# Second stage of a three-stage Perceiver-style block: order of key transfers, split first feed-forward chunk, rank products and partial sums

## The chip, the core and the metric

The kernel runs on one core of a Trainium2 chip (trn2). The core has five engines that run their own instruction lists and wait for each other by semaphores: PE (TensorE, matrix products; PEld is its weight load), DVE (VectorE), ACT (ScalarE), POOL (GpSimd) and SP, which here only issues DMA transfers. The metric is device time in microseconds (us); lower is better. A time is that of one whole execution.

## What is computed

The inputs are x (16 sequences of 128 tokens, 512 wide) and a context of 2048 rows for each sequence. Three residual steps follow each other; the change lies in the second and in the first part of the third.

```python
x = x + xattn(layernorm(x), ctx_1024, ...)          # stage 1: attention over the context, W_l
# self attention: 16 heads of 32; queries and keys from all of the 128 tokens of a sequence
q, k, v = (proj(Wq), proj(Wk), proj(Wv))
attn = softmax(q @ k^T / sqrt(512));  x = x + attn @ v
# feed-forward on h = layernorm(x), 2048 tokens
scores = softmax(h @ Wg);  weights, indices = top_k(scores, 4)      # 32 experts
pos = rank of a pair (token, expert) among the pairs of that expert, in token order; kept if pos < 1024
y[tok] += weight * swiglu(h[tok], W1[e], W3[e], W2[e])              # routed experts
z = swiglu(h, Ws1, Ws3, Ws2)                                        # shared part, 512 -> 512 -> 512
x = x + (y + z)
```

## The kernel before

Three functions run one behind the other with a barrier between them: `cross_attention` (stage 1), `self_attention_and_routing` (L806, stage 2: self attention, router, ranks, shared feed-forward) and `experts` (L1654, stage 3: gathers each expert's tokens by the table `pair_of_slot`, and adds to the output). All larger products are made in split form: an operand is held as a high and a low part, and `product` (L79) issues three matmuls (high by high, high by low, low by high; L81 to L83), so one product over 512 columns is three instructions of 128x512.

Stage 2 takes the 16 sequences in four groups of four (`G` = 4 samples; a sample j is one sequence of 128 tokens), in a loop of three rounds and a last one without a successor. In a group PE runs this list (`step`, L1584):

- projections of keys, values and queries of all four samples (`project_k`, `project_v`, `project_q`), and the first sample's scores;
- for each sample j (a pass): transposes of its probabilities (`turn_probs`, four quarters q of four heads), the next sample's scores (`score`), and mixing with the values (`mix`, 16 heads, one product of 33 columns for each). ACT makes the exponentials (`exps`) and copies transposed probabilities out of PSUM (`probsT_out`); DVE takes maxima (`maximum`), divides and adds the mixed values (`mix_out`) and makes the second layer norm (`moments`, `normed`, with POOL's `inverse_spread` for the root);
- the transposes of the normed sample (`turn_normed`), whose high half ACT copies (`normed_high`) and whose low half DVE subtracts (`normed_low`). In the passes the transposes of sample j - 1 stand in pass j; those of the last sample stand behind all passes;
- the router's logits (`gate_logits`, 12 products over all 512 tokens of the group), four chunks of the shared feed-forward (`shared_up`, 24 products for each chunk), between them the transposes of the logits (`turn_logits`) and the rank products (`rank_pairs`);
- two transposes of the next group's norms, and for each sample the sum over the four chunks (`shared_down`, 12 products), with the other two transposes between.

For scores, the keys of a sample are spread into a block-diagonal form by eight transfers on SP's queue (`spread_keys`, L984; four of high and four of low parts). There are two such buffers, `spread[0]` and `spread[1]`; the second is the memory of `hT_hi`, `hT_lo`, in which the shared feed-forward later keeps its inner values. Samples 2 and 3 reuse them, and so wait until samples 0 and 1 are scored. SP's queue also holds the stores of the normed samples (`normed_rows`), the load of the next group's x, and the stores of the sums (`out`, L1012), in the order in which `step` (L999) writes them; a wait in it holds all behind it.

DVE's list behind the attention (L1422 on) is: `shared_inner` of chunk 0, `choose` (top 4 of 32, one-hot, `taken`: how often each token takes each expert), `shared_inner` of chunk 1, the norm of the next group's first sample, `place` (ranks, slots, weights), `shared_inner` of chunk 2, the second norm, `shared_inner` of chunk 3, then norms, low halves and `shared_out` in turn. `shared_inner` c waits for ACT's gate (`shared_gate`) and that for PE's chunk c. When `place` is done, POOL sends 16 indirect transfers that scatter the pairs into `pair_of_slot`. Stage 3 begins when all engines have passed the barrier.

The lines that the text speaks of: L996 key transfers, L1009 stores of normed samples, L1088 ACT's copies, L1127 exponentials, L1284 to L1289 mixing on DVE, L1468 transposes of normed samples, L1522 of probabilities, L1533 mixing products, L1556 to L1559 rank products, L1165 gate, L1378 to L1380 inner values, L1074 scatters.

## Time and profile before

| | |
|---|---|
| median of 3 runs | 1768.58 us (1760.51 to 1772.11) |
| profiled execution, its own time | 1773.39 us |
| its span (first to last instruction) | 1771.6 us |
| PE busy | 1554.1 us, 88% of the span |
| PE weight loads busy | 1246.1 us, 70% |
| DVE busy | 1092.5 us, 62% |
| ACT busy | 919.2 us, 52% |
| POOL busy | 485.2 us, 27% |
| mean granted clock of TensorE | 0.918 of full speed |

The span is cut by the profile into instructions with start and length. Stage 2 runs from about 672 to 1283 us, one group of it from one line of projections to the next in about 143.4 us. Busy time of PE is no measure of its speed: matmuls overlap, and at the lower of its two clock levels (1.2 and 2.4 GHz) the same work is busy for twice as long. So the clock is read beside it. In a timeline row, the bracket at the end is the time for which the engine stood idle before the instruction, and what it was that ended the wait. A row with x4 is four instructions merged. The text counts "us in" from the time at which ACT can start the first gate of a group (950.21 in the group whose rows are shown).

### The profile page before, as it was taken

The numbers are of one execution on the slowest core, as the hardware profiler recorded it, in microseconds if no ns is written. First come the engines' busy times: TensorE is split into PE (matmuls) and PEld (weight loads), VectorE is DVE, ScalarE is ACT, GpSimd is POOL, SyncE is SP. The second block draws the span as 40 slices with busy tenths as digits, with TensorE's granted clock in tenths as the row PEclk, the third lists the DMA queues.
The fourth block names the chain that finished last, engine by engine and source line by source line (L and its number), as shares of the span: only waits on it lengthen the run. The fifth ranks groups of instructions, "written<-read, shape, count | busy, mean of one in ns | idle before, by whom it ended". The sixth has DMA issues, their size and how long they took to land. (4 is left out here: it accounts for less than half of the span.)

```text
span 1771.6 us, 25670 instructions
## 1 busy us (share of the span) xinstructions
PE 1554.1 (88%) x7228; PEld 1246.1 (70%) x7228; DVE 1092.5 (62%) x1667; ACT 919.2 (52%) x1590; POOL 485.2 (27%) x424
## 2 busy tenths in 40 slices
PE   3899999999999993979988987997769999999764
PEld 3677777877777772766776776776657877777553
DVE  5788788788888853455344344433356777777654
ACT  5676777676767742341251152242036666666553
POOL 0111221111112202000400400310326666666442
PEclk8899999999999995978978988987879999999877
DMA  7766666766666634210111111010078999999866
GB/s 242 246 232 227 216 217 227 240 235 228 231 222 211 226 124 159 83 60 7 42 36 36 48 36 36 32 40 25 26 270 243 254 270 260 273 251 274 248 206 193
DMA packets 101759, 298.14 MB, mean 168 GB/s; under 512 B 16881, under 2 KB 34290, under 8 KB 94546
## 3 DMA queue, kind: packets, MB, share of 16 engines
q1 hardware_dynamic: 81714, 255.06, 42.2%
q0 software_dynamic: 20000, 42.55, 11.3%
q8 instruction: 19, 0.31, 0.1%
q14 instruction: 26, 0.21, 0.0%
HBM read 254.77 MB, written 34.41 MB: 163 GB/s over the span
## 5 line engine op out<-in xcount | busy, mean ns | idle before, releaser
L506 DVE TENSOR_TENSOR xa_ctx_lo<-xa_raw,xa_ctx_hi 128x1024 fp32r<-128x1024 f32 x256 | 338.2, 1347 | 59.5 <-ACT xa_ctx_hi L358 58.7
L358 ACT ACTIVATE xa_ctx_hi<-xa_raw 128x1024 fp32r<-128x1024 f32 x256 | 265.6, 1059 | 136.4 <-DMA xa_raw<-ctx_cols 62.1
L1990 DVE TENSOR_TENSOR ex_w_lo<-ex_w_raw,ex_w_hi 128x1024 fp32r<-128x1024 f32 (+1 forms) x96 | 169.6, 1769 | 85.6 <-ACT ex_w_hi L1861 83.8
L81 PE MATMUL ex_up<-ex_w_hi,ex_xT_hi 128*128 128x512 f32 x320 | 141.8, 443 | 37.1 <-DVE ex_w_lo L1990 34.6
L1861 ACT ACTIVATE ex_w_hi<-ex_w_raw 128x1024 fp32r<-128x1024 f32 (+1 forms) x96 | 143.3, 1496 | 45.6 <-DMA ex_w_raw<-W_expert 45.6
L1810 POOL DMA_INDIRECT out<-ex_y,ex_near_pair x64 | 135.0, 2109 | 113.0 <-ACT ex_y L1895 50.8
L82 PE MATMUL ex_up<-ex_w_lo,ex_xT_hi 128*128 128x512 f32 x320 | 133.8, 418 | 0.0
L83 PE MATMUL ex_up<-ex_w_hi,ex_xT_lo 128*128 128x512 f32 x320 | 133.5, 417 | 0.0
L308 POOL TENSOR_TENSOR xa_var_eps<-xa_mean_var,xa_eps_pow 128x1 f32<-128x1 f32 x16 | 3.0, 190 | 469.4 <-DVE xa_mean_var L525 469.4
L1046 POOL TENSOR_TENSOR sa_var_eps<-sa_mean_var,sa_eps_pow 128x1 f32<-128x1 f32 x32 | 6.1, 190 | 418.5 <-DVE sa_mean_var L1236 418.5
L81 PE MATMUL xa_scores<-xa_ctx_hi,xa_cw_hi 128*128 128x512 f32 x256 | 102.8, 402 | 7.2 <-DVE xa_cw_lo L506 7.2
L81 PE MATMUL xa_summed<-xa_ctx_hi,xa_probsT_hi 128*128 128x512 f32 x256 | 107.2, 419 | 0.3
L81 PEld LDWEIGHTS ex_up<-ex_w_hi,ex_xT_hi 128*128 128x128 f32 x320 | 65.0, 203 | 52.4 <-issue 40.2
L82 PE MATMUL xa_summed<-xa_ctx_lo,xa_probsT_hi 128*128 128x512 f32 x256 | 101.1, 395 | 0.0
L83 PE MATMUL xa_summed<-xa_ctx_hi,xa_probsT_lo 128*128 128x512 f32 x256 | 101.1, 395 | 0.0
L82 PE MATMUL xa_scores<-xa_ctx_lo,xa_cw_hi 128*128 128x512 f32 x256 | 100.9, 394 | 0.0
L83 PE MATMUL xa_scores<-xa_ctx_hi,xa_cw_lo 128*128 128x512 f32 x256 | 100.5, 393 | 0.0
L1127 ACT ACTIVATE sa_probs<-sa_scores,sa_neg_max 128x128 f32<-128x128 f32 x256 | 73.4, 381 | 37.9 <-DVE sa_neg_max L1259 37.9
L1990 DVE TENSOR_TENSOR ex_xT_lo<-ex_turn,ex_xT_hi 128x512 fp32r<-128x512 f32 x81 | 55.6, 686 | 58.5 <-ACT ex_xT_hi L1861 58.5
L1259 DVE TENSOR_REDUCE sa_neg_max<-sa_scores 128x4 f32<-128x512 f32 x64 | 43.7, 688 | 66.3 <-PE sa_scores L83 65.4
L1533 PEld LDWEIGHTS sa_work<-sa_v,sa_probsT 128*128 128x128 f32 x512 | 77.2, 231 | 10.5 <-ACT sa_probsT L1088 8.6
L1807 POOL DMA_INDIRECT ex_xg<-normed_rows,ex_near_pair x64 | 75.9, 1186 | 22.1 <-issue 18.9
(300 smaller groups left out, 3918.6 us busy)
## 6 DMA issues: line engine op xcount, KB each, us to landing
ex_w_raw<-W_expert SPq DMA_DIRECT2D x50, 1536.0 KB, 9.1
xa_raw<-ctx_cols SPq DMA_DIRECT2D x128, 512.0 KB, 4.5
xa_raw<-ctx_rows SPq DMA_DIRECT2D x128, 512.0 KB, 4.4
out<-sa_acc SPq DMA_DIRECT2D x18, 256.0 KB, 2.0
xa_x_in<-x SPq DMA_DIRECT2D x16, 256.0 KB, 5.4
xa_raw<-W_lT SPq DMA_DIRECT2D x8, 512.0 KB, 4.6
x_rows<-xa_x SPq DMA_DIRECT2D x16, 256.0 KB, 5.2
normed_rows<-sa_xn_second SPq DMA_DIRECT2D x16, 256.0 KB, 2.0
```

Of the source, the lines that this page charges most:

```text
L81: nc.tensor.matmul(out, sh, mh, start=first, stop=False)
L82: nc.tensor.matmul(out, sh, ml, start=False, stop=False)
L83: return nc.tensor.matmul(out, sl, mh, start=False, stop=last)
L358: return nc.scalar.activation(out, src, ACT.Copy)
L506: return V.tensor_tensor(out, raw, hi.bitcast(F32), ALU.subtract)
L1127: last = nc.scalar.activation(probs[:, h, :], S[:, c, r * P:(r + 1) * P], ACT.Exp, bias=neg_max[:, h:h + 1])
L1259: V.tensor_reduce(neg_max[:, 4 * c:4 * c + 4], S[:, c, :].rearrange("p (r n) -> p r n", n=P), AX.X, ALU.max, negate=True).then_inc(max_don ...
L1533: last = nc.tensor.matmul(work[h // 8][:, (h % 8) * VW:(h % 8 + 1) * VW], probsT[:, h, :], v[:, j, h, :], start=True, stop=True)
L1807: pool.indirect_dma_start(xg[:, u, :], None, normed, bass.IndirectOffsetOnAxis(ap=pairs, axis=0)).then_inc(gathered[u], 16)
L1810: pool.indirect_dma_start(out, bass.IndirectOffsetOnAxis(ap=pairs, axis=0), y[:, u, :], None, compute_op=ALU.add).then_inc(added, 16)
L1861: return nc.scalar.activation(out, src, ACT.Copy)
L1990: return V.tensor_tensor(out, raw, hi.bitcast(F32), ALU.subtract)
```

## The change

The change has six parts, all in stage 2.

1. `spread_keys` for all four samples stands ahead of the stores of normed samples in SP's list.
2. ACT: the last quarter of the first sample's exponentials stands behind two copies of transposed probabilities.
3. `mixed_done` counts half samples, and `mix_out` waits for each half of the heads by itself. From the third sample on, `turn_normed` stands between the two last mixing groups, and `turn_probs` waits for the low half that was in the same PSUM bank only.
4. The first feed-forward chunk and the router's logits are made in two parts by columns: the first three samples (384 columns) ahead of the transposes of the last sample, the last sample (128 columns) behind them.
5. Ranks: DVE adds up the counts (`earlier`: what was counted before sample j) in `choose`, with one copy and four additions, and `rank_pairs` makes one product with `before` over all four samples and one with `ones`, instead of 14 small ones. It stands one half chunk later. `place` loses its own reduction and addition.
6. The sums over chunks 0 to 2 of the first two samples are made before the fourth chunk's values are waited for; its own product follows, and the transposes of the next group's third and fourth sample behind these.

```diff
-        R_SHIFTED, R_TAKEN, R_RANKED, ROUTE_STEPS = 11, 13, 16, 32
+        R_SHIFTED, R_TAKEN, R_RANKED, ROUTE_STEPS = 11, 17, 20, 35
...
             def step(g, more):
-                spread_keys(g, 0)
-                spread_keys(g, 1)
                 for j in range(G):
-                    if j + 2 < G:
-                        spread_keys(g, j + 2)
+                    spread_keys(g, j)
+                for j in range(G):
                     if more and j == G - 1:
...
                 exps(g, 0, 2)
-                exps(g, 0, 3)
                 for j in range(G):
                     probsT_out(g, j, 0)
                     probsT_out(g, j, 1)
+                    if j == 0:
+                        exps(g, 0, 3)
...
             def mix_out(g, j):
-                dve.wait_ge(mixed_done.sem, mixed_done.value(g, j + 1))
                 k0 = 6 * j
                 for w in range(2):
+                    dve.wait_ge(mixed_done.sem, mixed_done.value(g, 2 * j + w + 1))
...
+                V.tensor_copy(earlier[:, 0, :], counted[:]).then_inc(route_steps.sem, 1)
+                for j in range(G):
+                    dve.wait_ge(route_steps.sem, route_steps.value(g, 14 + j))
+                    V.tensor_tensor(earlier[:, j + 1, :] if j + 1 < G else counted[:], earlier[:, j, :], taken[:, j, :], ALU.add).then_inc(route_steps.sem, 1)
...
-                V.tensor_reduce(group_taken[:], taken[:].rearrange("p j e -> p e j"), AX.X, ALU.add).then_inc(route_steps.sem, 1)
-                dve.wait_ge(route_steps.sem, route_steps.value(g, 17))
-                V.tensor_tensor(counted[:], counted[:], group_taken[:], ALU.add).then_inc(route_steps.sem, 1)
...
-                if q == 0:
-                    pe.wait_ge(xnT_lo_done.sem, xnT_lo_done.value(g, G if j == 0 else G + max(0, j - 1)))
+                if j == 0 and q == 0:
+                    pe.wait_ge(xnT_lo_done.sem, xnT_lo_done.value(g, G))
+                elif j >= 2 and q == j % 2:
+
+                    pe.wait_ge(xnT_lo_done.sem, xnT_lo_done.value(g, G + j - 1))
...
-                for j in range(G):
-                    out = work[1][:, j * E:(j + 1) * E]
-                    nc.tensor.matmul(out, before[:], taken[:, j, :], start=True, stop=False)
-                    for i in range(j):
-                        nc.tensor.matmul(out, ones[:], taken[:, i, :], start=False, stop=False)
-                    last = nc.tensor.matmul(out, ones[:], counted[:], start=False, stop=True)
-                last.then_inc(ranks_done.sem, 1)
+                out = work[1][:, 0:G * E]
+                nc.tensor.matmul(out, before[:], taken[:].rearrange("p j e -> p (j e)"), start=True, stop=False)
+                nc.tensor.matmul(out, ones[:], earlier[:].rearrange("p j e -> p (j e)"), start=False, stop=True).then_inc(ranks_done.sem, 1)
...
-                    if j:
+                    if j == 1:
+                        turn_normed(g, G)
+                    mix(g, j, 2)
+                    if j >= 2:
                         turn_normed(g, G + j - 1)
-                    mix(g, j, 2)
                     mix(g, j, 3)
+
+                pe.wait_ge(xnT_lo_done.sem, xnT_lo_done.value(g, 2 * G - 1))
+                pe.wait_ge(w_lo, NW + 1)
+                shared_up(g, 0, 0, first_tokens)
+                shared_up(g, 0, 1, first_tokens)
+                gate_logits(g, first_tokens)
                 turn_normed(g, 2 * G - 1)
                 pe.wait_ge(xnT_lo_done.sem, xnT_lo_done.value(g, 2 * G))
-                pe.wait_ge(w_lo, NW + 1)
-                gate_logits(g)
-                shared_up(g, 0)
+                gate_logits(g, last_tokens)
+                shared_up(g, 0, 0, last_tokens)
+                shared_up(g, 0, 1, last_tokens)
                 turn_logits(g)
-                shared_up(g, 1)
+                shared_up(g, 1, 0)
+                shared_up(g, 1, 1)
+                shared_up(g, 2, 0)
                 rank_pairs(g)
-                shared_up(g, 2)
-                shared_up(g, 3)
+                shared_up(g, 2, 1)
+                shared_up(g, 3, 0)
+                shared_up(g, 3, 1)
+
+                early, late = range(CF - 1), range(CF - 1, CF)
                 if more:
                     turn_normed(g + 1, 0)
                     turn_normed(g + 1, 1)
-                shared_down(g, 0)
+                shared_down(g, 0, early)
+                shared_down(g, 1, early)
+                shared_down(g, 0, late)
                 if more:
                     turn_normed(g + 1, 2)
-                shared_down(g, 1)
+                shared_down(g, 1, late)
                 if more:
                     turn_normed(g + 1, 3)
-                shared_down(g, 2)
-                shared_down(g, 3)
+                shared_down(g, 2, range(CF))
+                shared_down(g, 3, range(CF))
```

Three places of the instruction order, as the built kernels have it. On SP's queue, where the keys of the third sample (into `sa_spread`) and of the fourth (into `sa_hT`) are issued, the list before was:

```order
L996 DMA sa_spread_hi<-sa_k_hi 32x4x128 [waits sa_scored]
L996 DMA sa_spread_hi<-sa_k_hi 32x4x128 x3
L996 DMA sa_spread_lo<-sa_k_lo 32x4x128 x4
L1008 ISA
L1009 ISA [waits sa_norm_steps]
L1009 DMA normed_rows<-sa_xn_second 128x512
L990 REGISTER_ALU
L996 DMA sa_hT_hi<-sa_k_hi 32x4x128 [waits sa_scored]
```

With the change the same place reads:

```order
L996 DMA sa_spread_hi<-sa_k_hi 32x4x128 [waits sa_scored]
L996 DMA sa_spread_hi<-sa_k_hi 32x4x128 x3
L996 DMA sa_spread_lo<-sa_k_lo 32x4x128 x4
L990 REGISTER_ALU
L996 DMA sa_hT_hi<-sa_k_hi 32x4x128 [waits sa_scored]
L996 DMA sa_hT_hi<-sa_k_hi 32x4x128 x3
L996 DMA sa_hT_lo<-sa_k_lo 32x4x128 x4
```

The store that waits for the first sample's norm (`sa_norm_steps`) no longer stands between the third and the fourth sample's keys.

On ACT, at the start of the first sample's pass (`sa_probs` is written by exponentials, `sa_probsT` by the copies of transposes), the list before was:

```order
L1127 ACTIVATE sa_probs<-sa_scores,sa_neg_max 128x128 x4
L1127 ACTIVATE sa_probs<-sa_scores,sa_neg_max 128x128 x4
L1088 ACTIVATE sa_probsT<-sa_turn 128x512
L1088 ACTIVATE sa_probsT<-sa_turn 128x512
L1127 ACTIVATE sa_probs<-sa_scores,sa_neg_max 128x128 x4
```

With the change:

```order
L1125 ACTIVATE sa_probs<-sa_scores,sa_neg_max 128x128 x4
L1086 ACTIVATE sa_probsT<-sa_turn 128x512
L1086 ACTIVATE sa_probsT<-sa_turn 128x512
L1125 ACTIVATE sa_probs<-sa_scores,sa_neg_max 128x128 x8
L1086 ACTIVATE sa_probsT<-sa_turn 128x512
```

Four exponentials moved from ahead of the two copies to behind them.

On PE, behind the last sample's mixing (`sa_v`), the transposes of the last norm and the router's products (`sa_wg`) followed before:

```order
L1533 MATMUL sa_work<-sa_v,sa_probsT 128x33 x3
L1463 REGISTER_ALU
L1468 MATMUL sa_turn<-sa_ident,sa_xn_second 128x128 [waits sa_probsT_read,sa_xnT_lo_done,sa_norm_steps]
L1468 MATMUL sa_turn<-sa_ident,sa_xn_second 128x128 x3
L1620 REGISTER_ALU
L1539 REGISTER_ALU [waits sa_w_lo,sa_xnT_lo_done]
L81 MATMUL sa_work<-sa_xnT_hi,sa_wg_hi 32x512 [waits sa_mix_steps]
```

With the change 24 feed-forward products (`sa_ws`) over 384 columns come first, and then 12 of the router:

```order
L1537 MATMUL sa_work<-sa_v,sa_probsT 128x33 x3
L1629 REGISTER_ALU
L81 MATMUL sa_scores<-sa_xnT_hi,sa_ws_hi 128x384 [waits sa_exp_done,sa_w_lo,sa_xnT_lo_done]
L82 MATMUL sa_scores<-sa_xnT_lo,sa_ws_hi 128x384
L83 MATMUL sa_scores<-sa_xnT_hi,sa_ws_lo 128x384
```

and only behind the router's last product over 384 columns the transposes, and then the part over 128:

```order
L83 MATMUL sa_work<-sa_xnT_hi,sa_wg_lo 32x384
L1464 REGISTER_ALU
L1469 MATMUL sa_turn<-sa_ident,sa_xn_second 128x128 [waits sa_probsT_read,sa_xnT_lo_done,sa_norm_steps]
L1469 MATMUL sa_turn<-sa_ident,sa_xn_second 128x128 x3
L1635 REGISTER_ALU
L81 MATMUL sa_work<-sa_xnT_hi,sa_wg_hi 32x128 [waits sa_mix_steps,sa_xnT_lo_done]
L82 MATMUL sa_work<-sa_xnT_lo,sa_wg_hi 32x128
L83 MATMUL sa_work<-sa_xnT_hi,sa_wg_lo 32x128
```

36 products that stood behind the transposes of the last norm became 36 ahead of them and 36 behind.

## Rows read from the trace of the kernel before

**Rows 1.** The page, second part: TensorE's granted clock in forty equal slices, in tenths.

```profile
PEclk8899999999999995978978988987879999999877
```

**Rows 2.** Busy time by stretch: span, then each engine's, then clock, DMA share, GB/s.

```profile
848.12:884.90 36.78, 36.69 (x158) 29.01 (x156) 9.66 (x17) 7.73 (x21) 19.36 (x18) 1.00 0.14 36
884.90:900.17 15.27, 13.33 (x61) 11.56 (x61) 5.01 (x9) 8.90 (x29) 0.00 (x0) 0.66 0.13 34
900.17:910.15 9.98, 8.87 (x66) 7.83 (x66) 6.70 (x15) 6.85 (x21) 0.76 (x2) 1.00 0.19 57
910.15:925.19 15.04, 13.58 (x64) 11.93 (x65) 6.76 (x14) 7.04 (x22) 0.74 (x2) 0.66 0.10 32
925.19:932.70 7.51, 6.25 (x54) 5.67 (x52) 4.14 (x10) 2.95 (x6) 0.74 (x2) 1.00 0.15 43
932.70:950.21 17.51, 11.15 (x43) 7.05 (x42) 4.13 (x10) 1.19 (x3) 0.74 (x2) 0.71 0.20 71
950.21:991.50 41.29, 37.31 (x169) 29.85 (x170) 25.19 (x68) 9.17 (x17) 2.95 (x8) 0.92 0.05 19
743.08:756.82 13.74, 11.80 (x61) 10.24 (x61) 5.01 (x9) 8.90 (x29) 0.00 (x0) 0.75 0.15 39
```

**Rows 3.** Timeline of PE, attention of one group: start, length, what, idle before it.

```profile
886.70 0.47 PE L81 MATMUL sa_scores<-sa_hT_hi,sa_xnT_hi 128*128 128x512 f32 x1 [0.71 <-DVE sa_xnT_lo L1267]
...
888.86 1.92 PE L1533 MATMUL sa_work<-sa_v,sa_probsT 128*128 128x33 f32 x8 [1.23 <-ACT sa_probsT L1088]
...
907.70 0.65 PE L1468 MATMUL sa_turn<-sa_ident,sa_xn_second 128*128 128x128 f32 x4 [1.02 <-ACT sa_probsT L1088]
...
908.19 1.87 PE L1533 MATMUL sa_work<-sa_v,sa_probsT 128*128 128x33 f32 x16
...
912.67 0.80 PE L81 MATMUL sa_scores<-sa_hT_hi,sa_xnT_hi 128*128 128x512 f32 x1 [1.46 <-DMA sa_hT_lo<-sa_k_lo]
...
930.35 0.65 PE L1468 MATMUL sa_turn<-sa_ident,sa_xn_second 128*128 128x128 f32 x4 [1.01 <-DVE sa_xn_second L1244]
```

**Rows 4.** Timeline of ACT, same group, first sample: start, length, what.

```profile
887.18 1.14 ACT L1127 ACTIVATE sa_probs<-sa_scores,sa_neg_max 128x128 f32<-128x128 f32 x4 [0.39 <-DVE sa_neg_max L1259]
888.20 1.10 ACT L1088 ACTIVATE sa_probsT<-sa_turn 128x512 f32<-128x512 f32 x2
```

**Rows 5.** Timeline of DVE, same group: the two halves of one sample's mixing.

```profile
900.38 0.21 DVE L1284 RECIPROCAL sa_head_inv<-sa_work 128x8 f32<-128x8 f32 x1 [1.46 <-PE sa_work L1533]
...
901.42 0.20 DVE L1284 RECIPROCAL sa_head_inv<-sa_work 128x8 f32<-128x8 f32 x1
```

**Rows 6.** Timeline of SP's queue, same group: the last sample's low keys.

```profile
908.65 2.52 SPq L996 DMA_DIRECT2D sa_hT_lo<-sa_k_lo  x4
```

**Rows 7.** Timeline of PE, after the last sample: the waits of this group.

```profile
937.58 1.11 PE L1468 MATMUL sa_turn<-sa_ident,sa_xn_second 128*128 128x128 f32 x4 [4.87 <-DVE sa_xn_second L1244]
...
940.18 0.63 PE L81 MATMUL sa_work<-sa_xnT_hi,sa_wg_hi 128*32 128x512 f32 x1 [1.49 <-DVE sa_xnT_lo L1225]
...
957.60 0.41 PE L1556 MATMUL sa_work<-sa_taken,sa_before 128*128 128x32 f32 x2 [1.27 <-DVE sa_taken L1335]
...
977.35 0.69 PE L81 MATMUL sa_work<-sa_ws_hi,sa_hT_hi 128*128 128x512 f32 x1 [2.37 <-DVE sa_hT_lo L1225]
```

**Rows 8.** Timeline of DVE, routing and shared feed-forward of this group.

```profile
964.15 0.19 DVE L1348 TENSOR_TENSOR expert_count<-expert_count,sa_group_taken 128x32 f32<-128x32 f32 x1
...
968.90 0.69 DVE L1378 SCALAR_TENSOR_TENSOR sa_hT<-sa_gate,sa_scores 128x512 f32<-128x512 f32 x1 [2.15 <-ACT sa_gate L1165]
...
976.60 0.69 DVE L1225 TENSOR_TENSOR sa_hT_lo<-sa_hT,sa_hT_hi 128x512 fp32r<-128x512 f32 x1 [0.70 <-ACT sa_hT_hi L1088]
```

**Rows 9.** Timelines of ACT, POOL and SP's queue, last group and hand-over.

```profile
1237.12 0.60 ACT L1165 ACTIVATE sa_gate<-sa_scores 128x512 f32<-128x512 f32 x1 [5.01 <-PE sa_scores L83]
...
1272.01 0.97 POOL L1074 DMA_INDIRECT pair_of_slot<-sa_pair,sa_scatter_to  x1 [0.30 <-issue]
...
1282.84 0.35 SPq L1746 DMA_DIRECT2D ex_near_pair<-pair_of_slot  x1
```

More of the change, by code:

```diff
@@ L867, in self_attention_and_routing @@
         counted = expert_count
-        group_taken = m.sb("group_taken", [P, E])
+        earlier = m.sb("earlier", [P, G, E])
         rank = m.sb("rank", [P, G * TOPK])
@@ L1566, in shared_up, with shared_down @@
                     pe.wait_ge(h_steps.sem, h_steps.value(g, 2 * (c - 1)))
[L1567 to L1575 removed]
+                cs = slice((part * CF + c) * P, (part * CF + c + 1) * P)
+                for k in range(KD):
+                    last = product(nc, S[:, 2 * (c % 2) + part, tokens], (ws13[0][:, k, cs], ws13[1][:, k, cs]),
+                                   (xnT_hi[:, k, tokens], xnT_lo[:, k, tokens]), k == 0, k == KD - 1)
+                if part and tokens is not first_tokens:
+                    last.then_inc(up_done.sem, 1)
+            def shared_down(g, j, chunks):
+                pe.wait_ge(hT_lo_done.sem, hT_lo_done.value(g, chunks[-1] + 1))
                 if j == 0:
@@ L1581, in shared_down @@
                     pe.wait_ge(acc_done.sem, acc_done.value(g, j - 1))
-                from_tokens(work[j % 2][:], j, (hT_hi, hT_lo), ws2, CF).then_inc(down_done.sem, 1)
+                for k in chunks:
+                    last = product(nc, work[j % 2][:], (hT_hi[:, k, tokens_of(j)], hT_lo[:, k, tokens_of(j)]), (ws2[0][:, k, :], ws2[1][:, k, :]),
+                                   k == 0, k == CF - 1)
+                if chunks[-1] == CF - 1:
+                    last.then_inc(down_done.sem, 1)
             def step(g, more):
```

41 lines of the change are left out of this document (18 added, 23 removed).

## The prediction

> **What bounds the kernel now.** I began with the page's row of granted clock over forty slices [rows 1]: the dips to 0.5 to 0.8 in the middle belong to the second stage, the only one that the diff touches. The stage runs the same work four times, for four samples each (a group below). I then cut one group into stretches and read span, PE's busy time and clock of each [rows 2]. The reader is to see three things. First, the projections (36.78 us) and most of the shared feed-forward are dense: PE busy throughout, clock 1.00, and 36.78 us over 158 products is 0.233 us a product. PE is the bound there and nothing in the change touches the projections. Second, the attention of the four samples takes 15.27, 9.98, 15.04 and 7.51 us, although the first and third do hardly more than the second: their clock is 0.66, the second's 1.00. A mean of 0.66 between the levels 1.2 and 2.4 GHz is about two thirds of the time, some 10 us, at 1.2. Third, the 17.51 us between the last sample and the end of the first feed-forward chunk have 6.4 us without a product, and a clock of 0.71.
>
> Next I asked PE's timeline what it did before the clock fell [rows 3]. In the first sample it waits 0.71 us for the low query halves and, 1.5 us later, 1.23 us for ACT; from there on products take twice as long. In the third it waits 1.46 us for the last sample's low keys, shortly after a wait of 1.02 us, and again falls to half speed. In the second sample it has a wait of 1.02 us and stays at full speed. So two waits close together cost some 5 us each besides their own length. The waits after the attention are read the same way [rows 7].
>
> **The change, part by part.** All sums are per group, at full clock where nothing else is said.
>
> *First sample.* ACT makes the exponentials of heads 12 to 15 (887.18) ahead of the two copies that PE waits for (888.20) [rows 4]. The change puts them behind. The copies then start when their transposes are done, the first is out about when the 3 score products end, and the 1.23 us wait goes. The exponentials moved back are wanted only after two more score groups and two mixing groups, some 3 us on: they are covered. The wait for the low queries (0.71) stays. If one wait alone does not bring the clock down, as in the second sample, this sample takes the second's 9.98 us less its wait of 1.02, less 0.5 for four transposes that the first has not, plus 0.71: 9.2. Gain 6.1. If the clock falls all the same: 1.2.
>
> *Mixing in two halves.* DVE's division of a sample's mixed values waits 1.46 us for the last of the 16 heads, then runs two halves, 1.04 us apart [rows 5]. The change lets the first half start after 8 heads, in time that DVE idles. Everything behind it on DVE (the norm of that sample, the next sample's first maximum, hence ACT's next exponentials) comes 1.04 us earlier. In the second sample that chain ends the pass: 1.0. If PE is the bound there instead: 0.
>
> *Third sample.* SP issues the last sample's keys only behind the store of the first normed sample; the last of them ends its issue at 908.65 + 2.52 = 911.17 [rows 6], and PE starts 1.5 us later, at 912.67 [rows 3]. The eight issues take 5.0 us, so they began near 906.1, 6.6 us before use. With the stores behind, SP waits for nothing but the second sample's scores, which PE has finished before 900.17 [rows 2]: the keys land within the second sample's pass. The wait of 1.46 goes, and the pass should look like the second after its change, 9.0 us. Gain 6.0; 1.5 if the clock still falls. The store that is now behind is late for nobody: its data is made in the middle of the second sample's pass, after the keys' issue, and its buffer is wanted two samples later.
>
> *Fourth sample.* The transposes of the third sample's norm now stand between two mixing groups, so the wait of 1.01 us [rows 3] is covered by 0.93 us of mixing (half of the 1.87 us at 908.19). Gain 0.9, at least 0.
>
> The attention thus gives 6.1 + 1.0 + 6.0 + 0.9 = 14.0, between 2.7 and 14.5.
>
> *After the last sample.* Before: 4.87 us of waiting for the last norm, transposes, 1.49 us for both halves of them [rows 7], then 12 router and 24 feed-forward products over 512 columns, partly at half speed: 17.51 us. Now 36 products over the first 384 columns stand ahead of the transposes, and 36 over the last 128 behind. The first 36 need the third sample's halves: 1.5 us after its transposes (the same chain as the 1.49), 0.9 of it under mixing, so 0.6. Then 36 × 0.175 (three quarters of 0.233) = 6.3; meanwhile DVE needs 1.0 for the second half and 2.8 for the norm (4.87 less two halves), which is covered. Then 0.4 for transposes, 1.5 for their halves, and the last 36. For a product over 128 columns no row stands: between 0.058 (a quarter of 0.233) and 0.117 (the 16 of 33 columns at 908.19 took 1.87, each with weights of its own [rows 3]). I take 0.117, since here too each brings its own weights: 4.2. Sum 0.6 + 6.3 + 0.4 + 1.5 + 4.2 + 0.1 = 13.1, gain 4.4. With 0.058 it is 6.5; with one more stretch at half speed (1.7, below) 2.7.
>
> The Trainium skill (TensorE: Matmul & The Clock Gate, Back-to-back issue gap) gives 81 ns for a product of 128 columns with its weight load, in a stream. By that the last 36 would take 2.9 us, and four groups 5 us less: 1686. No run here shows such a stream, and the row is kept.
>
> *From there to the group's end*, 41.29 us before. PE loses the wait of 1.27 for the counts [rows 7], and the 28 passes of 14 small rank products become 4 passes of 2 (0.5 us at 0.117). They stand 12 products (2.8 us) later, against counts that come 1.0 us later, so PE should find them ready; if not, the second half of chunk 2 and all behind it start up to 1 us late. The 72 products of chunks 1 to 3 end 0.3 + 16.8 + 0.5 = 17.6 us in. But DVE does not keep up. Before, its fourth low half ended at 976.60 + 0.69, 27.1 us in, with 2.15 us of waiting for PE in it [rows 8]. That wait goes, and a copy and four adds (0.19 each, as the one at 964.15) come for a reduction and an add: about +0.5. So 25.5. PE's transposes of the next group's second sample stand ahead of the new sums over three chunks, and their norm comes one feed-forward step (2.8 us) before that end: at 22.7. PE thus waits from 18 to 22.7, longer than the 2.37 us at 977.35 [rows 7]. Then 21 products (4.9), transposes 0.8 and, as after the 2.37, a stretch at half speed: 6.6 us at half in 41.29 at clock 0.92, over two such waits, cost 1.7 each. That is 30.1. DVE's first sum (0.7) and third norm (2.8) now follow both sums and not one, and PE has too little to cover them: 33.6. Transposes and 24 products: 39.6, with a second stretch at half speed 41.3. I take 40.4, about the middle: gain 0.9, between −1 and 3.6.
>
> *The last group* has no next one to norm. The stage's end was 1282.84, 45.7 us after the first gate at 1237.12 [rows 9], set by sums and stores. PE's sums, with no norm to wait for, now end before 30 us, but the 16 scatters of POOL end where they did (1272.97, 35.9 us in, an estimated 2 more to land): their input is not earlier relative to the gate, since what placing loses choosing gains. So 38, gain 7.7, at least 4, and POOL is the new bound.
>
> **Sum.** 14.0 + 4.4 + 0.9 = 19.3 for each of three groups; the first group's first sample was already 1.5 shorter (13.74) [rows 2]: 56.4. The last: 14.0 + 4.4 + 7.7 = 26.1. Together 82.5. The profiled execution took 1773.39 (span 1771.6, 1.8 around it): 1691. It stands 4.8 above the median of the three runs shown, 1768.58, so the same gain from the median would be 1686; the range covers both. A measurement can tell about 1% of this kernel from no change.
>
> **Rivals.**
> *The clock falls all the same* in the first and third samples. For it: the passes are thin, transposes and products of 33 columns. Against it: the second sample runs so at 1.00 with a wait of 1.02. Each keeps about 4.7 us a group: 1710 with one of them (chance 0.10), 1729 with both (0.08). The Trainium skill (same page, Part 4: PE-mode transpose) says that transposes do not raise the clock as other products do. By that rule this rival would be the likely one; the second sample speaks against it.
> *The end of the group stalls.* If the wait for the second norm and the one behind the sums each cost a longer stretch at half speed, the end gives −2.7 where I have +0.9, three times: 1702 (0.10).
> *Slower.* PE's longer wait ahead of the early sums (4.7 us against 2.37) keeps the clock at 1.2 GHz through the next group's projections and attention. Each us of dense work at half loses half. To end 1% above 1768.58, at 1786, three groups must lose 95 us, 63 us each at half: projections, feed-forward and more. Against it: the 2.37 us wait cost one short stretch, and the projections stand at 1.00. 0.05.
> *Hardly any change:* both falls of the clock and each other part at its lower bound: 3 × (2.7 + 2.7 − 1) − 1.5 + 9.4 = 21, or 1752 (0.05).
>
> **How the numbers follow.** The forecast has 0.62; at every upper bound it is 3 × 24.6 − 1.5 + 29 = 101, 1672. With run noise I start the range at 1665 and end it at 1729, the case of both falls. Faster by over 1% (under 1751) are all but the last two: 0.90; within 1%: 0.05; slower: 0.05.
>
> **What would show it.** Right: granted clock 1.00 in the first and third samples, passes of about 9 us; no PE wait for low keys; a PE wait of 4 to 5 us for the next group's second norm behind the last chunk; the scatters ending last before the hand-over at about 38 us behind the last gate; group length about 124 us. Wrong: clocks near 0.66 in those passes; products of 128 columns far from 0.12 us; a wait in front of the rank products; any new wait in the projections.

## The result and the profile after

The changed kernel takes 1691.68 us (median of four runs, 1686.67 to 1693.53) where the kernel before takes 1766.76 us (four runs, 1760.51 to 1772.11): a ratio of 0.959, 95% interval 0.9552 to 0.9628, 75.1 us by the medians. The forecast was 1691. The profiled execution took 1693.53, with a span of 1691.7.

The page's row of granted clock over forty slices, to be held against [rows 1]: between the start of stage 2 (the 5) and the hand-over to stage 3 (the 6) two slices of eleven are left at 8, where nine of thirteen stood at 7 or 8.

```profile
PEclk9899999999999999599899899999689999999887
```

The next fence has busy time by stretch, columns as in [rows 2]: the second group's projections, its four samples, the stretch from the last mixing to the first gate, and from there to the next group's projections; then the last two kinds of stretch in another group each (779.73 and 1042.71), and from the last group's first gate to the hand-over to stage 3.

```profile
833.75:870.53 36.78, 36.69 (x158) 29.00 (x156) 9.67 (x17) 7.74 (x21) 19.36 (x18) 1.00 0.14 36
870.53:879.55 9.02, 8.31 (x62) 7.43 (x61) 5.76 (x12) 8.11 (x28) 0.00 (x0) 1.00 0.25 63
879.55:888.48 8.93, 8.87 (x66) 7.83 (x66) 6.17 (x14) 7.39 (x23) 0.76 (x2) 1.00 0.28 83
888.48:896.94 8.46, 8.46 (x64) 7.83 (x65) 5.75 (x12) 6.03 (x19) 0.74 (x2) 1.00 0.08 31
896.94:904.02 7.08, 6.36 (x54) 5.70 (x53) 4.19 (x11) 3.89 (x9) 0.74 (x2) 1.00 0.08 29
904.02:918.20 14.18, 12.17 (x78) 11.04 (x78) 4.59 (x11) 1.19 (x3) 0.74 (x2) 0.88 0.28 96
918.20:959.80 41.60, 35.16 (x144) 28.05 (x145) 25.40 (x71) 9.06 (x17) 2.96 (x8) 0.88 0.05 19
779.73:792.30 12.57, 10.57 (x78) 9.44 (x78) 4.57 (x11) 1.19 (x3) 0.74 (x2) 1.00 0.35 110
1042.71:1083.23 40.52, 34.08 (x144) 27.10 (x145) 25.41 (x71) 9.05 (x17) 2.95 (x8) 0.92 0.05 19
1167.38:1210.30 42.92, 29.20 (x128) 23.02 (x128) 18.47 (x56) 5.34 (x10) 16.28 (x17) 0.87 0.08 25
```

All four samples now run at 1.00, and this holds in all four groups. The last part of a group is as long as before (41.29 in [rows 2]), and its clock is lower.

PE's timeline of that group has the waits that are left (the bracket is the idle time ahead, as in [rows 3, 7]), and three of the new products over 128 columns:

```profile
872.33 0.47 PE L81 MATMUL sa_scores<-sa_hT_hi,sa_xnT_hi 128*128 128x512 f32 x1 [0.71 <-DVE sa_xnT_lo L1266]
...
897.89 0.63 PE L1526 MATMUL sa_turn<-sa_ident,sa_probs 128*128 128x128 f32 x4 [0.31 <-DVE sa_xnT_lo L1224]
...
902.55 0.65 PE L1469 MATMUL sa_turn<-sa_ident,sa_xn_second 128*128 128x128 f32 x4 [0.41 <-DVE sa_xn_second L1243]
...
904.62 0.44 PE L81 MATMUL sa_scores<-sa_xnT_hi,sa_ws_hi 128*128 128x384 f32 x1 [0.60 <-DVE sa_xnT_lo L1224]
...
914.58 0.25 PE L81 MATMUL sa_work<-sa_xnT_hi,sa_wg_hi 128*32 128x128 f32 x1 [1.42 <-DVE sa_xnT_lo L1224]
...
915.32 0.27 PE L81 MATMUL sa_scores<-sa_xnT_hi,sa_ws_hi 128*128 128x128 f32 x1
...
917.89 0.27 PE L83 MATMUL sa_scores<-sa_xnT_hi,sa_ws_lo 128*128 128x128 f32 x1
...
940.54 1.11 PE L1469 MATMUL sa_turn<-sa_ident,sa_xn_first 128*128 128x128 f32 x4 [4.13 <-DVE sa_xn_first L1243]
...
952.19 0.65 PE L1469 MATMUL sa_turn<-sa_ident,sa_xn_first 128*128 128x128 f32 x4 [2.30 <-DVE sa_xn_first L1243]
```

The last two are the waits for the next group's second and fourth norm; before, this part had 1.27 us for the counts and 2.37 for a low half [rows 7]. The hand-over answers to [rows 9]: timelines of POOL and of SP's queue, and the view of the barrier's line, where each engine empties (columns: operation, count, shortest, median and longest in ns, start).

```profile
1202.52 0.97 POOL L1072 DMA_INDIRECT pair_of_slot<-sa_pair,sa_scatter_to  x1 [0.30 <-issue]
```

```profile
1210.30 0.35 SPq L1768 DMA_DIRECT2D ex_near_pair<-pair_of_slot  x1
```

```profile
L812 SPq DRAIN  x1: 7/7/7, 1199.8 to 1199.8; - x1
L812 POOLq DRAIN  x1: 5304/5304/5304, 1204.7 to 1204.7; - x1
```

SP, which waits for the stores, is at the barrier at 1199.8. POOL is there 10.2 us later: its last scatter ends at 1203.49, it begins to empty at 1204.7, and that takes 5.304 us.

### The profile page after: what moved, and what is told of

It is laid out like the page before. It is cut to its first block and busy times, and to the rows that moved or that the text cites. A ratio compares the mean times of both kernels' runs of the same rounds, so it can differ in the third digit from the quotient of the medians.

```text
span 1691.7 us, 25814 instructions
## 1 busy us (share of the span) xinstructions
PE 1498.0 (89%) x7276; PEld 1212.8 (72%) x7276; DVE 1091.9 (65%) x1679; ACT 917.4 (54%) x1590; POOL 474.5 (28%) x424
## 5 line engine op out<-in xcount | busy, mean ns | idle before, releaser
L2012 DVE TENSOR_TENSOR ex_w_lo<-ex_w_raw,ex_w_hi 128x1024 fp32r<-128x1024 f32 (+1 forms) x96 | 169.7, 1770 | 83.7 <-ACT ex_w_hi L1883 82.2
L1832 POOL DMA_INDIRECT out<-ex_y,ex_near_pair x64 | 125.8, 1965 | 117.9 <-ACT ex_y L1917 61.1
L1917 ACT ACTIVATE ex_y<-ex_down,ex_near_pair 128x512 f32<-128x512 f32 x64 | 44.0, 688 | 63.7 <-PE ex_down L83 63.7
L83 PEld LDWEIGHTS ex_up<-ex_w_hi,ex_xT_lo 128*128 128x128 f32 x320 | 64.1, 200 | 16.1
```

Source lines behind the costliest of these rows:

```text
L83: return nc.tensor.matmul(out, sl, mh, start=False, stop=last)
L1832: pool.indirect_dma_start(out, bass.IndirectOffsetOnAxis(ap=pairs, axis=0), y[:, u, :], None, compute_op=ALU.add).then_inc(added, 16)
L1917: nc.scalar.activation(y[:, u, :], down[u % 2][:], ACT.Copy, scale=weight).then_inc(y_done.sem, 1)
L2012: return V.tensor_tensor(out, raw, hi.bitcast(F32), ALU.subtract)
```

## Experiments

Kernels that ran together share a chip with runs of the kernel before, whose median was 1760 to 1770 us there. No experiment undoes part 3 or part 5 alone. "After" is the changed kernel. Stretches are read as above; a pair such as 15.3 at 0.67 is length and granted clock.

### Part 2 alone

The kernel before, with only this:

```diff
                 exps(g, 0, 2)
-                exps(g, 0, 3)
                 for j in range(G):
                     probsT_out(g, j, 0)
                     probsT_out(g, j, 1)
+                    if j == 0:
+                        exps(g, 0, 3)
```

> The kernel before with part 2 alone: the exponentials of heads 12 to 15 behind the two copies. Theory (two waits close together bring the clock down, one of them alone does not): the wait of 1.23 us goes, the wait of 0.71 us stays, granted clock 1.00 in the first sample, pass of 9.2 to 9.9 us where 15.27 were; the other passes as before. Gain 5.4 to 6.1 in three groups, 1.5 less in the first: 20 to 23 us, so 1744 to 1747 from 1766.8. Rival (the passes are thin and the clock falls all the same): clock 0.66 to 0.75, gain 1.2 in each group, 5 us in all, 1762.

1742.97 us against 1760.51, ratio 0.9912 (0.988 to 0.9944). The first, second, third and fourth sample of the second group:

```profile
885.12:894.13 9.01, 8.30 (x61) 7.43 (x61) 5.01 (x9) 8.11 (x28) 0.00 (x0) 1.00 0.23 58
894.13:904.10 9.97, 8.90 (x67) 7.84 (x66) 6.70 (x15) 7.31 (x23) 0.76 (x2) 0.99 0.19 57
904.10:919.51 15.41, 14.82 (x65) 12.91 (x65) 6.75 (x14) 7.19 (x22) 0.74 (x2) 0.56 0.10 31
919.51:929.02 9.51, 8.26 (x53) 7.65 (x52) 4.14 (x10) 2.94 (x6) 0.74 (x2) 0.76 0.32 101
```

The theory holds for the first sample: 9.01 to 9.08 us at 1.00 in all four groups. But not all of the gain arrives. Where 6 us were won, the half speed of the third sample now lasts longer: 0.56 where 0.66 was in [rows 2], and in two groups it reaches into the fourth sample (9.5 where 7.51 was). The first three groups are 1.3, 3.2 and 5.9 us shorter, not 6 each; the last is 9.4 shorter, 2.4 of it behind the first gate, which this edit does not touch (see the last group, behind the experiments).

The fall in this third sample begins ahead of its wait for the keys. PE's last wait before it is one of 0.98 us at the end of the second sample, and the transposes that open the third sample, with no wait ahead of them, already take 1.94 us where after has 1.06:

```profile
904.10 1.94 PE L1523 MATMUL sa_turn<-sa_ident,sa_probs 128*128 128x128 f32 x8
...
906.63 0.80 PE L81 MATMUL sa_scores<-sa_hT_hi,sa_xnT_hi 128*128 128x512 f32 x1 [0.59 <-DMA sa_hT_lo<-sa_k_lo]
```

So it was not two waits close together that brought the clock down here.

### Part 1 alone

The kernel before, with `spread_keys` for all samples ahead of the loop of stores, as in the diff above the prediction.

> The kernel before with part 1 alone: all four samples' key transfers ahead of the stores. Theory (the wait of 1.46 us for the low keys together with the one of 1.02 us brought the clock down in the third sample): no wait for low keys, clock 1.00 in the third sample, pass of 9 to 10 us where 15.04 were; first sample still at 0.66. Gain 5 to 6 in each of four groups: 20 to 24 us, 1743 to 1747 from 1766.8. Rival (the clock falls all the same, by the 1.02 us alone): 0.66, gain 1.5 in each, 6 us, 1761.

1753.89 us against 1760.51, ratio 0.997 (0.9932 to 1.0008), an interval that reaches no change; its ten runs lie between 1746.97 us (mean granted clock 0.932) and 1772.21 us (0.914). First, second and third sample, in the second group and then in the third:

```profile
882.54:896.27 13.73, 11.79 (x61) 10.19 (x61) 5.01 (x9) 8.41 (x29) 0.00 (x0) 0.75 0.16 42
896.27:906.22 9.95, 8.90 (x67) 7.84 (x66) 6.68 (x15) 7.20 (x23) 0.76 (x2) 1.00 0.25 74
906.22:915.73 9.51, 8.88 (x65) 7.83 (x65) 6.74 (x15) 6.86 (x22) 0.75 (x2) 1.00 0.07 28
1019.18:1035.06 15.88, 13.94 (x61) 12.17 (x61) 5.02 (x9) 8.91 (x29) 0.00 (x0) 0.64 0.18 45
1035.06:1049.52 14.46, 14.46 (x66) 12.95 (x66) 6.82 (x14) 7.15 (x21) 0.75 (x2) 0.57 0.13 41
1049.52:1059.19 9.67, 8.90 (x65) 7.84 (x65) 6.67 (x15) 6.85 (x22) 0.74 (x2) 1.00 0.07 27
```

The third sample is cured in all groups (9.5 to 9.7 at 1.00). But the fall in the first sample, which this part leaves, reaches through the second sample in two groups of four (14.4 at 0.57 where 9.98 at 1.00 was), and takes the gain back there. For the third sample the 5 to 6 us that I expected are there (5.4 to 5.6 in the first three groups); as the gain of a kernel with this part alone they are not.

### Both together, without the rest

> The kernel before with parts 1 and 2 together and nothing else. Alone they gave 17.5 and 6.6 us by the medians, where the prediction had 20 to 23 and 20 to 24. Theory (each part alone only moves the fall of the clock to another sample, both together leave no wait that starts one): clock 1.00 in the first and the third sample of all groups, stage 2 shorter by 10 to 11 us in each group, 40 to 46 us, 1718 to 1725 from 1765; the times of single runs lie closer together than those of part 1 alone did. Rival (the parts simply add): 24 us, 1741.

1730.97 us against 1760.44, ratio 0.9836 (0.9762 to 0.991): 29.5 us, more than the 24 of the two apart, under the 40 that I expected. The profiled execution, at 1726.95, lies lower than the median; its stage 2 is 43.4 us shorter than in the profiled execution before (535.04 against 578.49), as expected, but that execution, at 1773.39, lies above all four runs of the median before. The first sample takes 9.0 to 9.1 us in all groups, the third 9.5 at 1.00 in two, and 10.2 in the others:

```profile
1031.40:1041.57 10.17, 10.11 (x65) 8.96 (x66) 6.77 (x15) 7.01 (x21) 0.74 (x2) 0.87 0.07 26
```

PE has no wait in this sample; the last one ahead of it is 1.00 us, at the end of the second. So here too a single wait of 1.00 us brought the clock down, for a short time. The runs lie between 1721.14 (clock 0.942) and 1737.32 (0.934), and four runs do not show that they lie closer together than the ten of part 1 alone. In after no such wait is left at the end of the second sample, and it is gone as well without part 4 (below), so the mixing in halves of part 3 is probably part of the cure; that is by elimination only.

### After without part 2

> The changed kernel with part 2 undone: the exponentials of heads 12 to 15 ahead of the two copies again. Theory (the waits of 0.71 and 1.23 us close together bring the clock down in the first sample, also with everything else changed): granted clock 0.64 to 0.75 in the first sample, pass of 13.7 to 15.9 us where 9.02 are, 4.7 to 6.9 us in each of four groups; 1710 to 1718 from 1691.7. Rival (with the mixing in halves and the keys in time the pass is dense enough): clock 1.00, only the wait of 1.2 us comes back, 5 us in all, 1697.

1711.14 us, ratio 0.9661 (0.9586 to 0.9735) against the 0.959 of after; the two intervals overlap, and the reading rests on the traces, where the four first samples together take 20.2 us more. The first sample, in the first and in the second group, and PE's two waits in each:

```profile
746.32:756.82 10.50, 8.59 (x62) 7.41 (x61) 5.73 (x12) 8.30 (x28) 0.00 (x0) 1.00 0.22 56
871.98:887.28 15.30, 13.36 (x61) 11.59 (x61) 5.97 (x12) 8.90 (x29) 0.00 (x0) 0.67 0.15 39
```

```profile
748.08 0.47 PE L81 MATMUL sa_scores<-sa_hT_hi,sa_xnT_hi 128*128 128x512 f32 x1 [0.68 <-DVE sa_xnT_lo L1265]
...
750.25 1.08 PE L1536 MATMUL sa_work<-sa_v,sa_probsT 128*128 128x33 f32 x8 [1.23 <-ACT sa_probsT L1086]
```

```profile
873.77 0.47 PE L81 MATMUL sa_scores<-sa_hT_hi,sa_xnT_hi 128*128 128x512 f32 x1 [0.71 <-DVE sa_xnT_lo L1265]
...
875.94 1.92 PE L1536 MATMUL sa_work<-sa_v,sa_probsT 128*128 128x33 f32 x8 [1.23 <-ACT sa_probsT L1086]
```

The same two waits, with 0.9 us of products between them, bring the clock down in three groups and leave it at 1.00 in one. So the theory needs a weaker form: these two waits make the fall likely, not certain. A sample that keeps the clock pays 1.5 us for them, one that loses it 6.3.

### After without part 1, and after again on the same chip

> The changed kernel with part 1 undone: the stores of normed samples between the key transfers again. Theory: PE waits 0.6 to 1.5 us for the last sample's low keys in the third sample, and the granted clock falls there in most groups: 15 us where 8.44 are, 6 us in three or four of four groups, 1709 to 1716 from 1691. Rival (that wait alone starts no fall, the samples around it being denser): 4 to 6 us in all, 1697.

> The changed kernel itself, run beside the two others to have its time on the same chip. 1687 to 1694, ratio to the kernel before 0.955 to 0.963; granted clock 1.00 in all samples of all groups, and between last mixing and first gate 12.6 us at 1.00 or 14.2 us at 0.88, whichever it is by the wait of 0.60 us ahead of it.

Without part 1 1705.13 us, ratio 0.9673 (0.9608 to 0.9738); after again 1690.82 us, ratio 0.962 (0.9547 to 0.9693), on the same chip: part 1 is worth 14.3 us there by the medians, though the single runs overlap. In the profiled executions the four third samples take 11.9 us more. The third sample, in the second and in the last group, and the wait of the last:

```profile
891.09:901.22 10.13, 8.73 (x64) 7.86 (x65) 5.83 (x12) 6.18 (x19) 0.75 (x2) 1.00 0.15 46
1143.40:1158.89 15.49, 13.54 (x67) 12.03 (x66) 5.96 (x13) 6.35 (x19) 0.74 (x2) 0.67 0.10 30
```

```profile
1146.42 0.50 PE L81 MATMUL sa_scores<-sa_hT_hi,sa_xnT_hi 128*128 128x512 f32 x1 [1.95 <-DMA sa_hT_lo<-sa_k_lo]
```

In three groups PE waits 1.34 to 1.40 us for the low keys, and the clock stays at 1.00; in the last it waits 1.95 us and the clock falls. The rival was nearer in the mechanism, since in three groups the wait alone comes back; the time lies between the rival's 1697 and the theory's 1709.

### After without the split of the first chunk

> The changed kernel with part 4 undone: the last norm's transposes first, then the router and the first chunk over all 512 columns. By the prediction's term (4.4 us for each of four groups) 1709; by the difference of the two traces (17.51 us before, 14.18 after between last mixing and first gate, 3.3 for each) 1705. Theory: a PE wait of 3.8 to 4.9 us for the last norm is back, and the granted clock of this stretch falls to 0.7 to 0.75. Rival (the half samples of mixing have made the norm early enough that the split is worth little): under 2 us a group, 1692 to 1699.

1711.09 us, ratio 0.9746 (0.9719 to 0.9773). From last mixing to first gate, second group, and PE's wait in it:

```profile
906.92:925.16 18.24, 11.47 (x42) 7.10 (x42) 4.58 (x11) 1.19 (x3) 0.74 (x2) 0.72 0.24 75
```

```profile
912.20 1.11 PE L1469 MATMUL sa_turn<-sa_ident,sa_xn_second 128*128 128x128 f32 x4 [5.28 <-DVE sa_xn_second L1243]
```

18.2 to 18.5 us in every group, where after takes 12.6 to 14.2. The split is worth 4 to 6 us a group, the largest gain of the change outside the samples, and the rival is out. The wait is longer than the 4.87 of [rows 7], since DVE has the third sample's low half to make first (from 906.77 on), and divides the last sample's values only from 907.37 on, 0.5 us behind the end of PE's mixing.

### After without the sums ahead, and the same with the norms out of the way

> The changed kernel with part 6 undone: no sums over three chunks ahead; transposes of the next group's third and fourth norm between the whole sums of samples 0, 1 and 2. Theory that the sums ahead help: 12 products less behind the last inner values, up to 2.8 us a group lost, 1692 to 1703. Rival (the sums ahead delay the first sum, and DVE's third and fourth norm behind it, by more than they save, since PE must first wait for the second norm): 2 to 3 us gained in each of three groups, nothing in the last, whose end POOL sets: 1683 to 1686.

1688.14 us, ratio 0.9595 (0.9561 to 0.9629): no difference to after that can be told. In the profiled execution the end of a group takes 39.0 to 40.0 us where after has 40.5 to 41.6. Within the changed kernel part 6 thus gives nothing; the rival had the sign, and about half of the size. The prediction had named the cause: PE stands for the next group's second norm, not for inner values. So I moved the norms on DVE into its idle time, which after shows as two waits of 4.58 and 4.31 us (here with the two rows that end them), and on PE the whole sum of sample 2 ahead of the last transposes:

```profile
913.83 0.69 DVE L1224 TENSOR_TENSOR sa_xnT_lo<-sa_turn,sa_xnT_hi 128x512 fp32r<-128x512 f32 x1 [4.58 <-ACT sa_xnT_hi L1086]
918.83 0.69 DVE L1379 SCALAR_TENSOR_TENSOR sa_hT<-sa_gate,sa_scores 128x512 f32<-128x512 f32 x1 [4.31 <-ACT sa_gate L1163]
```

```diff
                 norm(g, 2 * G - 1)
+                if more:
+                    norm(g + 1, 0, x_next)
                 normed_low(g, 2 * G - 1)
+                if more:
+                    norm(g + 1, 1, x_next)
                 shared_inner(g, 0)
                 choose(g)
                 shared_inner(g, 1)
-                if more:
-                    norm(g + 1, 0, x_next)
                 place(g)
                 shared_inner(g, 2)
                 if more:
-                    norm(g + 1, 1, x_next)
+                    norm(g + 1, 2, x_next)
                 shared_inner(g, 3)
                 if more:
                     normed_low(g + 1, 0)
-                    norm(g + 1, 2, x_next)
                     normed_low(g + 1, 1)
...
                 shared_down(g, 1, late)
+                shared_down(g, 2, range(CF))
                 if more:
                     turn_normed(g + 1, 3)
-                shared_down(g, 2, range(CF))
```

> The changed kernel with the next group's norms on DVE moved: the first ahead of the last sample's low half and the second ahead of the first inner values (DVE is idle there for 4.6 and 4.3 us), the third ahead of the fourth inner values, the fourth behind the first sum; on PE the sum of sample 2 ahead of the last transposes. Theory (PE's waits of 4.13 and 2.30 us for these norms, and the stretches at half speed behind them, are what the end of a group still pays): both waits go, 41.5 us from gate to the next projections become 33 to 35, 6.5 to 8.5 us in each of three groups, 1666 to 1672. Rival (the end is bound by DVE's inner values, whose list is as long as before): 2 to 3 us a group, 1683 to 1686.

1660.86 us, ratio 0.9396 (0.9323 to 0.9469). The end of a group:

```profile
904.37:935.45 31.08, 30.80 (x144) 24.86 (x145) 22.60 (x65) 9.19 (x17) 1.49 (x4) 1.00 0.05 21
```

9.4 to 10.5 us less in each of three groups, more than I expected: both waits are gone, PE is busy for 30.80 of 31.08 us, and the clock stays at 1.00. What the norms and the moved sum give each was not told apart. Then part 6 was undone in this version:

> The version with the next group's norms moved (31.07 us from gate to the next projections), with part 6 undone: no sums over three chunks ahead. Theory (part 6 is worth something only where nothing else holds PE there: in the changed kernel the norms did, here they don't): behind the transposes PE waits 3 to 4 us for the fourth chunk's low half, with a stretch at half speed behind it, and the end of a group takes 34 to 37 us; 3 to 6 us more in each of three groups, 1670 to 1679 from 1660.9. Rival (the sums ahead are worth nothing here either): 31 us, 1659 to 1663.

1670.91 us, ratio 0.9509 (0.9482 to 0.9537):

```profile
912.01:948.24 36.23, 32.38 (x145) 26.07 (x145) 22.66 (x65) 9.15 (x17) 1.48 (x4) 0.95 0.04 14
```

```profile
934.50 0.50 PE L81 MATMUL sa_work<-sa_ws_hi,sa_hT_hi 128*128 128x512 f32 x1 [3.85 <-DVE sa_hT_lo L1224]
```

36.2 to 37.0 us. The same edit that gives nothing behind the wait for the norm gives 5 to 6 us a group once that wait is gone.

### The last group

Here choosing and placing stand ahead of the first inner values in the last group alone, and PE's transposes of the logits and rank products earlier to match; ACT's list likewise:

```diff
+                if more:
+                    shared_inner(g, 0)
+                    choose(g)
+                    shared_inner(g, 1)
+                else:
+                    choose(g)
+                    place(g)
+                    shared_inner(g, 0)
+                    shared_inner(g, 1)
```

> The changed kernel with the last group's choosing and placing ahead of its first inner values, the transposes of its logits and the rank products earlier on PE. Theory (the end of stage 2 is set by POOL: 16 scatters of 1.27 us, then 1.2 us to land and 5.3 us in which POOL empties before the barrier): the first scatter starts 8 us behind the end of the attention's last products where it was 15.3 behind the first gate; hand-over 5 to 7 us earlier, 1685 to 1687. Rival (the sums, delayed by 5 us on DVE, become the end): gain under 3 us, 1689 to 1692.

1679.76 us, ratio 0.9489 (0.9415 to 0.9563). From the end of the last group's mixing to the hand-over, first after, then this kernel, and this kernel's barrier line:

```profile
1153.21:1210.30 57.09, 41.37 (x204) 34.05 (x204) 23.05 (x67) 6.53 (x12) 17.02 (x19) 0.87 0.07 24
```

```profile
1153.14:1202.86 49.72, 41.89 (x204) 33.44 (x204) 23.33 (x67) 6.29 (x12) 16.76 (x19) 0.96 0.08 28
```

```profile
L812 SPq DRAIN  x1: 7/7/7, 1202.6 to 1202.6; - x1
L812 POOLq DRAIN  x1: 5304/5304/5304, 1196.7 to 1196.7; - x1
```

7.4 us less, of which some 1.6 is a fall of the clock ahead of the first gate that after had in this execution; the median lies 12 us lower, more than this stretch shows. POOL is done emptying at 1202.0 and SP is there at 1202.6: the two ends are now level, and a further gain would need both. Both versions together:

> Both of the two versions above together. Theory: the gains add, as they lie in different groups: 25 to 32 us under the changed kernel, 1660 to 1667. Rival: as the rivals above, 1680.

1653.73 us, ratio 0.9333 (0.9257 to 0.9409), the fastest kernel of this study, below the 1660 that I expected at best. In the profiled executions the gains add: stage 2 is 30.2 and 7.2 us shorter than in after with one version each, and 38.2 with both.

## Why the prediction came right, and where its terms did not

The forecast of 1691 met 1691.68, but by more luck than the working shows. The sum of 82.5 us was taken from the profiled execution, 1773.39, which turned out 6.6 us above the median of four runs. Between the starts of the first projections and the hand-overs, stage 2 takes 578.49 us before and 503.46 after: 75.0 us, which is the 75.1 of the medians. The sum was 7.5 us too large and the start 6.6 us too high. Most of it probably is noise of a stage that the change does not touch (the four runs of the median were not profiled): from the hand-over to the end of the span it was 488.8 us before and 481.4 after, and 474 to 494 over the fourteen profiled kernels.

Term by term, from the stretches of all four groups:

| term, us | forecast | measured in the four groups |
|---|---|---|
| first sample | 4.6, 6.1, 6.1, 6.1 | 4.7, 6.3, 6.3, 6.2 |
| second | 1.0 each | 1.0, 1.1, 1.0, 0.8 |
| third | 6.0 each | 6.6, 6.6, 6.6, 7.5 |
| fourth | 0.9 each | 0.4, 0.4, 0.4, 0.5 |
| last mixing to first gate | 4.4 each | 4.9, 3.3, 4.9, 3.1 |
| from there to the end | 0.9, 0.9, 0.9, 7.7 | -0.2, -0.3, 0.8, 2.8 |
| projections | 0 | -0.7, 0, 0, 0 |

**The samples** went as forecast: 14.0 for a full group against 14.3 in the second. The clock is 1.00 in all sixteen, as in those of seven more kernels run here that keep parts 1 to 3 (128 samples with after's, in which PE never waits for more than 0.83 us). The rivals in which the clock falls all the same are out. The rule of the Trainium skill on transposes (TensorE: Matmul & The Clock Gate, Part 4: PE-mode transpose) would have made these rivals the likely ones. Every sample holds at least 16 transposes and runs at 1.00, so no trace here bears that reading out; as each holds other products too, the rule itself is not tested.

What was wrong in the account of the clock is "two waits close together cost some 5 us each". The 1.5 us between the waits of the first sample was a misreading, too: [rows 3] have the first product at 886.70 and the start of the second wait at 887.63, 0.9 us later. The same waits of 0.7 and 1.23 us cost a fall in three groups of after without part 2 and not in the first. With part 2 alone and with parts 1 and 2, single waits of 0.98 to 1.00 us started one. Single waits of 1.34 to 1.40 us did not and one of 1.95 did. So to remove the waits was right, but what starts a fall in the single case the runs leave open. And the parts are not independent, as the sum took them to be: by the medians part 1 alone gives 6.6 us (not clear of no change) and part 2 alone 17.5, and undone in after they cost 14.3 and, by the ratios and by the medians, 13 to 20.

**Fourth sample.** The wait of 1.01 us for the third sample's norm was to be covered by 0.93 us of mixing; it shrank, but 0.41 of it is left at 902.55, and a new one of 0.31 for a low half came. Together they took half of the gain.

**Last mixing to first gate.** The working is right in its pieces: 0.60 us of waiting (0.6 forecast), 36 products over 384 columns at 0.175 at full clock, 1.42 (1.5) for the halves. The 36 products over 128 columns were mis-sized, 4.2 forecast, 3.4 measured: the 24 of the feed-forward take 0.11 each (915.32 to 917.89 in 23 steps), close to the value taken, but the router's 12 take 0.06 (914.58 to 915.32), the lower bound. The 81 ns of the Trainium skill (same page, Back-to-back issue gap) lie between the two. The stretch is 12.6 us at full clock, 0.5 under the forecast, and 14.2 in two groups in which the clock falls once (0.88), a gain of 3.1 to 3.3 where the lower bound had 2.7 for this case.

**End of a group.** The mechanism is right to a few tenths: PE's wait for the second norm ends 22.3 us in (940.54 less 918.20), forecast 22.7; the one behind the sums ends 34.0 in (952.19), forecast 33.6 (the norm that the working calls the third is the fourth sample's); the half speed is there (0.88), and behind both waits. Taking the middle between one and two such stretches was the weak step: three groups take 41.5, 41.6 and 40.5 us, so the gain is 0.1 on the mean and not 0.9. What I had not seen is that the wait can be removed: 4.58 and 4.31 us of idle DVE stood ahead of it.

**The last group** is the step that failed, 7.7 forecast, "at least 4", and 2.8 measured. That POOL would be the new bound was right, and its last scatter ends 36.1 us in, where I had 35.9. But behind it I put "an estimated 2 more to land", and it takes 6.8: 1.2 to land, 5.304 us in which POOL empties at the barrier, and 0.3 to the first transfer of stage 3. The view of the barrier's line shows the same 5.304 us in the kernel before, from 1274.3 to 1279.6, under the stores that ended later:

```profile
L812 POOLq DRAIN  x1: 5304/5304/5304, 1274.3 to 1274.3; - x1
L812 SPq DRAIN  x1: 7/7/7, 1282.6 to 1282.6; - x1
```

I had read only busy time, in which it does not appear. With it POOL's end stands at 35.9 + 1.3 + 5.3 + 0.3 = 42.8, 2.9 us below the old end, and the sum would have been 77.7.

Even of the 2.8 most is not the change's. Three kernels whose last group ends as it did before (part 2 alone, part 1 alone, both) take 43.3 us from the last first gate to the hand-over, at a clock of 0.92, where the profiled execution before took 45.7 at 0.85 with nearly the same waits. For part 2 alone:

```profile
1221.25:1264.55 43.30, 35.25 (x152) 27.98 (x152) 18.28 (x53) 5.33 (x10) 15.63 (x17) 0.92 0.08 25
```

There POOL is done emptying at 1264.1 and SP at the barrier at 1264.3. In the other two POOL is 0.4 us ahead of SP. So in all three POOL stood almost level with the stores already, and only some 0.4 us were to be had here; the other 2.4 are a lower clock in the one execution from which the forecast took its start.

## What to carry to other kernels

Where an engine's clock depends on what it did just before, a wait can cost more than its length, but not surely; remove all waits of a thin stretch together, since one that is left can take back what another gave. Before an edit is costed, ask what the engine waits for at that place: sums made ahead gave nothing behind a wait for a norm, and 5 to 6 us once the norm was moved into idle time of another engine. Read the barrier's own line before you name a new bound: an engine that empties counts as not busy. And hold the stretch from which a term starts against other executions that share it.

## What the runs showed of the hardware that was not expected

- The granted clock can fall with one set of waits in one group and not in the next: 0.68 and 1.23 us left 1.00 (10.50 us), 0.71 and 1.23 us gave 0.67 (15.30 us). A single wait of 0.98 us was followed by a fall (part 2 alone), single ones of 1.34 to 1.40 us were not (after without part 1). What decides in the single case is open.
- A fall can outlast the sample in which it begins: 0.57 over all of a second sample (14.46 us) in which PE has no wait of its own.
- GpSimd takes 5.304 us to empty at the barrier, the same in all fourteen profiled kernels; PE takes 4.38 to 4.39 us by the same view.
- A product over 128 columns takes 0.06 us in the router's twelve, whose weights have 32 columns, and 0.11 in the feed-forward's 24, whose weights have 128.
- Stage 3, untouched, differs by 20 us between profiled executions (474 to 494 us).
